# Order of the opening work in an eight-core macaron layer: second half of x, scale tile, norm passes

### Which function is being tuned?

```python
x = x + 0.5 * ffn(layernorm(x), qweights, scales, ...)      # three blocks of two linears
x = x + mamba(layernorm(x), W_in, conv_w, ..., W_out)
x = x + 0.5 * ffn(layernorm(x), qweights, scales, ...)      # the same weights again

def ffn(h):                                   # x is 8 x 2048 x 1024
    for blk in range(3):
        y = qlora_linear(h, 2 * blk)
        y = gelu(layernorm(y, gamma, beta))
        h = qlora_linear(y, 2 * blk + 1) + h
    return h

def qlora_linear(x, i):                       # 1024 x 1024, scale per group of 16, rank 32
    w = (q[i] / 7.5 - 1.0) * repeat(scale[i], 16)
    return x @ w.T + bias[i] + (x @ la[i].T) @ lb[i].T
```

### What does the change do?

The second half of x is asked for after integer chunk 3 instead of 4. ScalarE scales the scale tile before it prepares the low-rank factors. Among the eight chunks, the sums of the first tile's norm on TensorE and its variance on VectorE stand at k = 5 instead of 6; the two scaling passes stand one each at k = 6 and 7 instead of both at 7, and the two shifting passes stand ahead of the last chunk's add. GpSimd casts the second tile after the eighth chunk instead of the sixth.

```diff
@@ pe_ffn
             for k in range(8):
                 pe_deq(e, k)
-                if k == 6:
+                if k == 5:
                     pe_ln(e, 0)
@@ dve_ffn
                 dve_deq_q(e, k)
                 if k:
                     dve_deq_w(e, k - 1)
-                if k == 6:
+                if k == 5:
                     dve_ln_mid(e, 0)
-                if k == 7:
-                    dve_ln_scale(e, 0, 0)
-                    dve_ln_scale(e, 0, 1)
-            dve_deq_w(e, 7)
+                if k in (6, 7):
+                    dve_ln_scale(e, 0, k - 6)
             dve_ln_shift(e, 0, 0)
             dve_ln_shift(e, 0, 1)
+            dve_deq_w(e, 7)
             dve_bias(e)
@@ act_ffn
+            act_scale(e, 0)
             act_lora(e, 0)
-            act_scale(e, 0)
             for h in range(2):
                 act_cast(e, h)
                 act_ln_sq(e, 0, (h,))
@@ pool_ffn
-                if k in (5, 13, 19):
-                    pool_cast(e, {5: 1, 13: 2, 19: 3}[k])
+                if k in (7, 13, 19):
+                    pool_cast(e, {7: 1, 13: 2, 19: 3}[k])
@@ sp_ffn
-                if k in (2, 4, 7, 9, 12, 13, 16, 18):
-                    sp_x(e, 0, (2, 4, 7, 9, 12, 13, 16, 18).index(k))
+                if k in (2, 3, 7, 9, 12, 13, 16, 18):
+                    sp_x(e, 0, (2, 3, 7, 9, 12, 13, 16, 18).index(k))
```

### What does the profiler show before the change?

How to read it: one execution, slowest core, us unless ns; L and a number is a source line. 1 busy time by engine, 2 the same in 40 slices (tenths; PEclk the granted TensorE clock), 3 DMA queues, 4 the chain that set the end, 5 groups by cost and what they waited for, 6 DMA issues and landing times.

```text
span 1562.8 us, 24952 instructions; the slowest of 8 cores (1551.6 to 1562.8 us)
## 1 busy us (share of the span) xinstructions
PE 1405.8 (90%) x7267; PEld 630.2 (40%) x7267; DVE 959.4 (61%) x1208; ACT 819.8 (52%) x1185; POOL 435.0 (28%) x569
## 2 busy tenths in 40 slices
PE   1588899999898887899999999999889899999997
PEld 0233344444443333344444444444334344444443
DVE  3685665666886545658635883676566653444556
ACT  3454544554555556576437652774344655464552
POOL 0121231111322353636822663246343000000000
PEclk9899999999999988899999999999999999999999
DMA  7664688559764545333553355335705301400055
GB/s 200 178 174 106 150 198 198 138 126 239 208 203 135 155 128 145 88 90 104 152 169 89 102 137 183 96 108 162 214 36 163 114 1 55 135 1 0 1 168 182
DMA packets 89928, 204.44 MB, mean 131 GB/s; under 512 B 12436, under 2 KB 21944, under 8 KB 87832
## 3 DMA queue, kind: packets, MB, share of 16 engines
q1 hardware_dynamic: 74296, 150.03, 33.3%
q0 software_dynamic: 14336, 52.21, 12.8%
q10 hardware_dynamic: 1168, 0.62, 0.2%
HBM read 171.99 MB, written 53.87 MB: 145 GB/s over the span
## 4 chain that ended last, share of the span: by engine, by line
PE 73%; DVE 8%; issue 7%; DMA 5%; ACT 4%; POOL 2%; DVEq 0%; SPq 0%; ACTq 0%; POOLq 0%
PE ps L493 36%; PE ps L566 14%; PE ps L718 7%; PE ps L577 3%; DMA wi<-winb 2%; PE ps L688 2%; PE ps L425 1%; PE ps L639 1%; PE ps L640 1%; DVE hb L826 1%; PE ps L402 1%; PE ps L704 1%; PE ps L446 1%; ACT ybuf L1371 1%; PE ps L408 1%
## 5 line engine op out<-in xcount | busy, mean ns | idle before, releaser
L493 PE MATMUL ps<-hb,wbuf 128*128 128x512 bf16 x1536 | 356.4, 390 | 30.4 <-DVE hb L826 25.6
L493 PE MATMUL ps<-ybuf,wbuf 128*128 128x512 bf16 x1536 | 343.9, 380 | 11.2 <-DVE wbuf L870 5.1
L566 PE MATMUL ps<-hb,wi 128*128 128x512 bf16 x1120 | 267.1, 387 | 14.3 <-DMA wi<-winb 11.0
L493 PEld LDWEIGHTS ps<-hb,wbuf 128*128 128x128 bf16 x1536 | 150.5, 100 | 228.2 <-issue 65.2
L493 PEld LDWEIGHTS ps<-ybuf,wbuf 128*128 128x128 bf16 x1536 | 149.3, 98 | 197.8 <-issue 24.5
L1354 ACT ACTIVATE ybuf<-ps,bc_sb 128x512 bf16<-128x512 f32 x192 | 128.8, 683 | 168.7 <-PE ps L493 168.7
L955 DVE SCALAR_TENSOR_TENSOR hb<-ps,bc_sb,hb 128x512 bf16<-128x512 f32 x192 | 140.0, 746 | 92.9 <-PE ps L493 92.7
L566 PEld LDWEIGHTS ps<-hb,wi 128*128 128x128 bf16 x1120 | 109.4, 99 | 149.8 <-issue 28.3
L1371 ACT ACTIVATE ybuf<-ybuf,lnb_sb,lnw_sb 128x512 bf16<-128x512 bf16 x192 | 138.6, 801 | 0.3
L907 DVE TENSOR_TENSOR sqb<-ybuf 128x2048 bf16<-128x2048 bf16 x48 | 57.8, 1221 | 122.5 <-ACT ybuf L1354 122.5
L718 PE MATMUL ps<-yb,wo 128*128 128x512 bf16 x512 | 114.9, 379 | 0.0
(11 more groups left out here) (178 smaller groups left out, 1998.1 us busy)
## 6 DMA issues: line engine op xcount, KB each, us to landing
wi<-winb SPq DMA_DIRECT2D x140, 256.0 KB, 3.2
qi<-wqt SPq DMA_DIRECT2D x48, 512.0 KB, 9.3
xh<-xin SPq DMA_DIRECT2D x16, 1024.0 KB, 12.6
wo<-woutb SPq DMA_DIRECT2D x64, 256.0 KB, 3.6
wdq<-wbuf POOLq DMA_DIRECT2D x48, 256.0 KB, 9.9
wbuf<-wdq SPq DMA_DIRECT2D x48, 256.0 KB, 6.3
out<-xh POOLq DMA_DIRECT2D x10, 1024.0 KB, 7.5
cd<-cdgb SPq DMA_DIRECT2D x72, 128.0 KB, 2.1
```

Of the source, the lines that this page charges most:

```text
L493: mm = e.matmul(out=bank(G % 3), lhsT=wtile(call, w, dc)[:, och * 128:och * 128 + 128], rhs=hchunk(dc, t) if which == 1 else ychunk(n, dc) ...
L566: mm = e.matmul(out=ubank(u), lhsT=wslot(u)[:, dc * 128:(dc + 1) * 128], rhs=hchunk(dc, t), start=dc == 0, stop=dc == 7)
```

### How fast was the old version?

| quantity | value |
|---|---|
| time, median of 2 runs | 1563.52 us (1563.09 to 1563.96) |
| profiled execution, its own time | 1564.54 us |
| profiled execution, span of the slowest core (7) | 1562.8 us |
| spans of the eight cores | 1551.6 to 1562.8 us |
| busy share of the span: PE, DVE, ACT, POOL | 90%, 61%, 52%, 28% |
| PE busy in the first four slices of 39 us, in tenths | 1, 5, 8, 8 |
| moved in these slices | 200, 178, 174, 106 GB/s |

### What was predicted before the run?

It took the first 62 us as bound by a chain of transfers and in-order VectorE work, then TensorE. Gains of 8 and 3.4 us less 2.5 lost made about 9 us: 1554.5 us, between 1549.5 and 1561.

### Faster or slower?

New time over old: 0.9971, so close to no change.

The changed kernel took 1558.29 us (median of 37 runs) against 1563.12 us (36 runs of the kernel before); the ratio is 0.9971, 95% interval 0.9960 to 0.9982, so about 4.5 us less (2.8 to 6.3). That lies within the range forecast and is half of the 9 us in the sum.

A forecast was written before the change was run, and what follows sets the result against it.

The forecast's parts named there:

- the range forecast: Whole kernel: a time between 1549.5 and 1561 us, with 1554.5 us as the predicted value.
- the 9 us in the sum: Whole kernel: net gain of about 9 us, from 8 + 3.4 - 2.5.
- what the start gains reaches the end nearly whole: After the first large matmul: TensorE sets the pace, so the start's gain or loss reaches the end nearly whole.
- Scale tile first, VectorE's first dequantisation and the requests behind it about 3 us sooner: Opening: scale multiply ahead of the factors releases VectorE's first dequantisation, weight slots and next weight requests about 3 us sooner.
- x asked for sooner, the chunk behind it 8 us earlier together with the scale edit: Opening: 1 MB of x (about 5 us) leaves the next weight chunk's way; with the scale edit it lands about 8 us earlier.
- 3.4 us from the norm's passes freed of GpSimd's cast: First tile's norm: scaling and shifting pairs no longer overlapped by GpSimd's cast, 2.35 instead of 4.04 us each, giving 3.4 us.
- 2.5 us lost again, because the second tile's cast is late: After the start: second tile's cast is later and ScalarE squares that tile before emptying the first PSUM bank; costs 2.5 us.
- the 11 of the sum: Opening, slowest core: first large matmul starts near 51 instead of 62.04 us, before the 2.5 us loss.
- The rival in which late weight chunks starve TensorE after the start: After the start: VectorE, held at sums behind chunk 5, frees weight slots later; 1567 us; over 2% slower had chance 0.01.

### Why was the prediction right in direction and twice too large?

The main cause of the measured 4.5 us: two edits, each by itself, shorten the chain of transfers ahead of TensorE's first large matmul, and some 3 us of that are given back at once because ScalarE cannot empty the first PSUM bank that much sooner. Over eight cores TensorE starts at 48.5 us instead of 58.1 or 55.3 (two executions of the kernel before), 6.8 to 9.6 us sooner; the first bank is emptied at 57.8 instead of 64.4 or 61.5, only 3.7 to 6.6 us sooner. From there the lead hardly changes: 4.5 to 7.6 us at the third tile. At the end, the mean of the eight spans was 1551.0 us against 1554.3 and 1554.8 for two sets of the kernel before (medians over the timed executions that the ratios rest on). So the step that what the start gains reaches the end nearly whole held, but from the first evacuation on, not from the first matmul.

**What sets the first evacuation.** ScalarE scales the second weight's scale tile, prepares two groups of factors, squares the second tile and only then empties the bank. On every core of the change the bank is emptied 12.0 to 12.1 us after that scaling begins (core 4: 45.83 and 57.87 us), and in the two executions of the kernel before 12.0 to 13.1 us, as here on core 7 (over 12.1 on the half of the cores where VectorE's bias sums, behind the norm's passes, came last):

```profile
54.27 1.06 ACT L1386 ACTIVATE scb<-scb 128x1024 f32<-128x1024 f32 x1 [3.53 <-DMA scb<-sct]
...
66.52 0.67 ACT L1354 ACTIVATE ybuf<-ps,bc_sb 128x512 bf16<-128x512 f32 x1
```

SyncE asks for this scale tile once chunk 4 of the first weight has been built, so but for those cases, of up to 1.0 us, the evacuation follows the weight's chunks and not the norm. Counted from the building of chunk 4's weight (means), the change starts TensorE after 18.2 us instead of 20.1 to 20.3, but scales the scale tile after 15.5 instead of 14.1 to 14.3. These two shifts, some 2.0 and 1.2 to 1.4 us, are about the 3 us that are given back.

**Scale tile first, VectorE's first dequantisation and the requests behind it about 3 us sooner: right for the requests.** The first dequantisation itself came 7.0 us sooner (11.88 instead of 18.84), but its weight also needs the low-rank factors. VectorE's first weight came 2.4 us sooner; with this edit undone in the changed kernel, the first evacuation came at 60.7 instead of 57.8 us.

**x asked for sooner, the chunk behind it 8 us earlier together with the scale edit: right in mechanism, too large.** Put alone into the kernel before, the request took it to 0.9984 of the time (0.9972 to 0.9995) and removed VectorE's 8.11 us wait; taken out of the change, so that the scale edit and the norm's new places were left, it was 0.9981 (0.9969 to 0.9994); the scale edit alone has no time that can be used. Its slack was there: from 18 to 26 us the transfers of core 7 had run at 120 and 116 GB/s, and with the change those of core 4 ran at 297 and 237. The two edits do not need each other, since each lets the requests flow sooner. Together they brought the building of chunk 4's weight, which follows the arrival of chunk 5 in VectorE's order, from 37.8 or 35.2 us to 30.3 (means): 4.8 to 7.5 us sooner, where the sum had 8.

**3.4 us from the norm's passes freed of GpSimd's cast: the step that failed.** The sum took the first tile's two scaling and two shifting passes at 4.04 us a pair instead of 2.35, from the slowest core, where a cast ran over each pair. Over the eight cores, lengthened passes (2.6 to 2.9 us instead of 1.2) were 9 of 32 in one execution of the kernel before and 7 of 32 in another, 1.5 to 1.9 us per core. And what the norm's and the cast's new places free is TensorE's start alone. Counted from the building of chunk 4's weight, ahead of which none of the moved work stands (means, one execution each): with the scale edit in place, TensorE started after 17.7 instead of 19.8 us, and the first evacuation came after 26.8 us both ways; with the x edit in place, TensorE started after 18.3 instead of 18.7 us, and the evacuation came after 28.2 us both ways.

**2.5 us lost again, because the second tile's cast is late: the size was near, the cause was another.** The lead shrinks by 3.0 us from TensorE's start to the first evacuation. ScalarE, not GpSimd, was the cause: it waited 6.2 to 8.5 us, by core, for the second weight's scale tile and then prepared the later factors, 7.4 us, one after the other, ahead of the squares. With the factors put ahead of that tile, and GpSimd's cast untouched, the first evacuation came at 55.1 instead of 57.8 us and the kernel took 0.9942 of the time before (0.9925 to 0.9959). Against the change's 0.9971 that is 4.5 us less, each timed against its own runs of the kernel before (six runs for the 0.9942). The wait cost more than the 2.5 us for which TensorE idled on average: behind it, eight matmuls took 3.5 us instead of 1.9 on six of eight cores, and on core 4 the granted clock behind it was 0.50, half of the 1.00 ahead of it.

**The base.** All terms were read from one execution on its slowest core, where the first large matmul started at 62.04 us; the other cores started from 53.4 us on, and a second execution had a mean of 55.3 instead of 58.1. A sum from the latest core counts waits that the others do not have, and the time of the slowest core is then set by another core: from slowest to slowest core TensorE started 13.8 us sooner (48.24 instead of 62.04), more than the 11 of the sum, and yet the time fell by 4.5.

The rival in which late weight chunks starve TensorE after the start did not occur: but for the one for ScalarE, TensorE's waits of over 1.2 us in the 90 us behind its start are those of the kernel before, and for the second weight it waited 1.7 to 1.9 us both times.

### What carries over to other kernels?

When an opening is shortened, follow the gain past the first matmul to the first thing that must come back from another engine, here an emptied PSUM bank, and look at what that engine does in program order ahead of it. Work whose data has landed should not stand behind a wait for data that has not. On a kernel of many cores read such terms from several cores, or from two executions, before summing them.

### What did the runs show of the hardware?

A pass of VectorE with two SBUF operands (bf16, 128 x 2048) took 1.22 us alone and 2.91 us when GpSimd's cast of x was already running: in the kernel before, on core 7, the cast ran from 51.81 to 54.16 us and the pass from 52.32 to 55.23, that is, 1.08 us past the cast's end. The Trainium skill, page "SBUF — State Buffer", section "Who interferes with whom", says that a VectorE instruction with two SBUF inputs contends with a GpSimd one that reads SBUF, and that the order of issue decides which of the two blocks; the trace agrees with its 2.91 against 1.22 us. The lines of the scaling passes in the kernel before (core 7) and in the change (core 4), with shortest, median and longest in ns and the starts of the first and the last:

```profile
L819 DVE TENSOR_TENSOR hb<-hb,lr_sb x2: 1210/2060/2910, 52.3 to 55.2; 128x2048 bf16<-128x2048 bf16 x2
```

```profile
L819 DVE TENSOR_TENSOR hb<-hb,lr_sb x2: 1218/1219/1220, 39.4 to 43.2; 128x2048 bf16<-128x2048 bf16 x2
```

In the change, TensorE's granted clock was 1.00 (2.4 GHz) ahead of the wait of 3.10 us on core 4 and 0.50 (1.2 GHz) behind it, where eight matmuls took 3.57 us; on core 6, after a wait of 1.03 us, it stayed at 1.00 and eight took 1.89. The Trainium skill, page "TensorE: Matmul & The Clock Gate", Part 1, says that the throttled state is the default and activity releases it; the windows of core 4 agree, with 0.71 in the first 4.9 us of the large matmuls and 1.00 behind them.
